# Cross-attention on eight cores: heads of a unit over three PSUM banks, value groups in halves, transposes moved

## The chip, the cores and the metric

One Trainium2 chip, all eight NeuronCores. Every core runs the same program on its own two of the sixteen sequences; no core talks to another. The metric is the device time of the slowest core in microseconds.

## The reference

A cross-attention block with four groups of context tokens, each with its own keys, values and softmax; the results of the four are added.

```python
B, S, C = (16, 128, 320); CA = 512; HEADS = 20; HD = 16
q = heads(x @ to_q_w)
for g in (txt: 77 tokens, obj: 4, oth: 4, ip: 43):
    k, v = heads(ctx[:, g] @ to_k_w[g]), heads(ctx[:, g] @ to_v_w[g])
    out += merge(softmax(q @ k.T / sqrt(HD)) @ v)
out = out @ to_out_w + to_out_b + x
```

All data are float32. "Text" below is the group of 77 tokens, "image" that of 43, "small" the two of 4.

## The kernel before, in words

A core has B = 2 batches of 128 queries. The 20 heads are worked on in five units (UNITS, numbers n = 0 to 4) of four heads; in a unit, j (0, 1) and e (0, 1) name the heads. The order on each engine is the order in which the code is written; engines meet through semaphores alone. TensorE (`pe`) does this:

- 44 warming matmuls, then the query projection (`project_queries`, three chunks of rows xq[0], xq[1], xq[2] of 128, 128 and 64 partitions), then `turn_queries` for three chunks c: transposes of the padded queries into PSUM (`q_at`), which ScalarE and VectorE copy out as `qs`.
- Text keys and image keys (L254, L263) from weights that ScalarE, VectorE and GpSimd have put in head order (`wkh`); the small groups' part (`small_part`, L234) into `ps_p` bank 1, which ScalarE copies to `ks_part` (L513, L515); image values (L274) into `ps_o` bank 0, which ScalarE copies to `vip` (L518) and SyncE then moves into the value matrix `vbd` by DMA; small keys (L269).
- Scores (L290) of units 1 and 0, whose maxima by group VectorE takes (`maxima`, L568 and L570) and writes into `q_pad` as additional key dimensions. `turn_maxima` (L344) transposes these, ScalarE copies them to `qt` (L496), and the turned scores (L297) come out with the maxima taken off and the keys on the partitions.
- ScalarE's `exponentials` (L501) makes pT of a unit from two banks in one instruction of 1024 columns. `value_unit(n, b)` (L354) multiplies by `vbd`: four matmuls, one for each head of batch b, each giving 64 columns of values (16 for each group) and the four sums. Then VectorE's `normalise` (L577, L579) divides, and GpSimd's `sum_groups` (L666, L670) adds the four groups of a unit into `on`; for the last unit VectorE does (`last_sum`, L586).
- `turn_heads` (L359) transposes `on` in three chunks of columns, ScalarE copies to `oT` (L536 to L542), and `output` (L363) multiplies by to_out_w, chunk 1 first, then 0, then 2. VectorE adds input and bias (`result`, L593), SyncE stores.

PSUM has eight banks, named as four tensors of two. The heads of a unit stand in `ps_o`, batch b in bank b, those of unit 4 in `ps_p`. So a value group of unit n and batch b waits for the division of the same batch of unit n - 1, which empties the bank (`o_norm`).

## Time and profile before

| | before |
|---|---|
| median of 2 runs | 59.59 us (59.45 to 59.72) |
| profiled execution | 59.49 us |
| span of its slowest core (core 0) | 57.7 us |
| spans of the eight cores | 55.9 to 57.7 us |
| TensorE busy | 48.2 us (84%) |
| VectorE busy | 25.8 us (45%) |
| ScalarE busy | 16.5 us (29%) |
| GpSimd busy | 15.1 us (26%) |
| bytes moved | 7.93 MB |

All times in the rows are us from the first instruction of the core shown, core 0 unless another is named. A row of the timeline has a start, a duration, the engine (PE matmul, PEld weight load of TensorE, DVE VectorE, ACT ScalarE, POOL GpSimd, SPq SyncE's queue), the line, the operation, what is written and read, and how many. One f32 matmul of the program is two matmul records and two weight loads. Brackets at a row's end give the idle time ahead of it and what ended it. Weight loads run ahead of the matmuls they belong to, so the first load of a group is the best mark for where TensorE begins it.

### The profile page before, as it was taken

To read this page: it belongs to the slowest core of one execution; us is meant where nothing else is said; L and a number is where in the kernel's file an instruction comes from. 1 tells how busy PE (TensorE), PEld (TensorE's weight loads), DVE (VectorE), ACT (ScalarE), POOL (GpSimd) and SP (SyncE) were. 2 spreads that over 40 slices of the span, in tenths; PEclk is the share of its full clock that TensorE was granted. 3 is DMA by queue.
4 is the path that set the end of the run, shared out by engine and by line. 5 is a ranking of instruction groups with operands and counts; after the bars stand their busy time and mean duration, and the time that the engine had idled before them with its cause. 6 is when DMAs were issued, how large, how long until landed. Compare 5 with 4: busy or idle time off the path is not lost.

```text
span 57.7 us, 1110 instructions; the slowest of 8 cores (55.9 to 57.7 us)
## 1 busy us (share of the span) xinstructions
PE 48.2 (84%) x452; PEld 37.0 (64%) x452; DVE 25.8 (45%) x68; ACT 16.5 (29%) x31; POOL 15.1 (26%) x24
## 2 busy tenths in 40 slices
PE   3997989689999769499999999998499299989710
PEld 3995635569999147185447579986498199764200
DVE  2900051629806903029503669808844036853330
ACT  0350003557400210300345587217030942040100
POOL 6991062029830000000000000070071601980000
PEclk9999999999999999999999999999999999999985
DMA  0498999999999999404965100000000000000033
GB/s 0 105 270 153 227 325 335 319 279 312 312 351 313 351 330 351 181 28 85 231 121 195 66 11 6 0 0 0 0 11 0 0 0 0 0 0 0 0 114 114
DMA packets 3116, 7.93 MB, mean 137 GB/s; under 512 B 466, under 2 KB 1256, under 8 KB 3112
## 3 DMA queue, kind: packets, MB, share of 16 engines
q1 hardware_dynamic: 2824, 7.55, 42.8%
q10 hardware_dynamic: 288, 0.33, 2.7%
q8 instruction: 3, 0.05, 0.4%
q14 instruction: 1, 0.01, 0.0%
HBM read 7.44 MB, written 0.33 MB: 135 GB/s over the span
## 4 chain that ended last, share of the span: by engine, by line
PE 51%; DMA 23%; SPq 11%; DVE 4%; ACT 4%; issue 2%
DMA wv<-in_wv 23%; PE ps_o L354 12%; PE ps_s L290 7%; PE ps_t L363 7%; PE ps_o L274 4%; PE ps_p L274 4%; PE ps_t L274 4%; SPq L190 3%; PE ps_p L354 3%; SPq L191 3%; SPq L193 2%; PE ps_p L344 2%; PE ps_t L297 2%; DVE q_pad L568 2%; PE ps_o L234 2%
## 5 line engine op out<-in xcount | busy, mean ns | idle before, releaser
L666 POOL TENSOR_TENSOR oh<-og 128x256 f32<-128x256 f32 x4 | 2.9, 725 | 28.6 <-DVE og L579 28.6
L354 PE MATMUL ps_o<-vbd,pT 128*128 128x128 f32 x64 | 8.5, 281 | 2.2 <-ACT pT L501 1.1
L354 PEld LDWEIGHTS ps_o<-vbd,pT 128*128 128x128 f32 x64 | 7.6, 191 | 2.8 <-ACT pT L501 2.5
L568 DVE TENSOR_REDUCE q_pad<-ps_s 128x8 f32<-128x616 f32 (+1 forms) x8 | 4.9, 654 | 7.4 <-PE ps_s L290 4.8
L290 PEld LDWEIGHTS ps_s<-kx,qs 32*128 32x128 f32 x64 | 3.9, 186 | 2.3 <-issue 1.7
L290 PE MATMUL ps_s<-kx,qs 32*128 32x128 f32 x64 | 4.6, 282 | 0.7 <-ACT vip L518 0.7
L370 PE MATMUL ps_s<-zeros 128*128 128x128 bf16 x44 | 4.4, 293 | 1.0 <-DVE zeros L601 1.0
L501 ACT ACTIVATE pT<-ps_t 128x1024 f32<-128x1024 f32 x4 | 4.1, 1024 | 3.8 <-PE ps_t L297 2.4
L370 PEld LDWEIGHTS ps_s<-zeros 128*128 128x128 bf16 x44 | 4.2, 140 | 1.0 <-DVE zeros L601 1.0
L297 PE MATMUL ps_t<-qt,kx 32*128 32x128 f32 x64 | 4.6, 283 | 0.0
L363 PE MATMUL ps_t<-wo,oT 128*128 128x320 f32 (+1 forms) x12 | 4.1, 458 | 0.5 <-ACT oT L542 0.4
L214 PE MATMUL ps_o<-xq 128*128 128x320 f32 (+1 forms) x12 | 3.8, 449 | 0.8 <-DMA xq<-in_xq 0.8
L689 POOL COPY wkh<-wk 128x256 f32<-128x256 f32 x4 | 3.3, 852 | 3.9 <-DMA wk<-in_wk 3.9
L297 PEld LDWEIGHTS ps_t<-qt,kx 32*128 32x128 f32 x64 | 3.9, 186 | 0.1
L577 DVE RECIPROCAL rz<-ps_o 128x16 f32<-128x16 f32 x8 | 2.0, 253 | 4.1 <-PE ps_o L354 4.1
L254 PE MATMUL ps_t<-cc,wkh 128*128 128x154 f32 x24 | 3.6, 298 | 0.4 <-DVE wkh L599 0.4
L254 PEld LDWEIGHTS ps_t<-cc,wkh 128*128 128x128 f32 x24 | 3.2, 190 | 0.6 <-DVE wkh L599 0.6
L579 DVE TENSOR_TENSOR og<-ps_o,rz 128x256 f32<-128x256 f32 x8 | 3.4, 424 | 0.3
L214 PEld LDWEIGHTS ps_o<-xq 128*128 128x128 f32 (+1 forms) x12 | 2.1, 188 | 2.1 <-DMA xq<-in_xq 1.5
L274 PE MATMUL ps_o<-wv,cc 128*86 128x320 f32 x8 | 2.6, 447 | 0.8 <-DMA wv<-in_wv 0.8
L549 DVE SCALAR_TENSOR_TENSOR kx<-ps_t,half_of,ind 128x240 f32<-128x240 f32 x6 | 2.3, 460 | 2.0 <-PE ps_t L263 2.0
L599 DVE COPY wkh<-wk 128x256 f32<-128x256 f32 x4 | 2.3, 621 | 1.9 <-DMA wk<-in_wk 1.9
(88 smaller groups left out, 73.6 us busy)
## 6 DMA issues: line engine op xcount, KB each, us to landing
wks<-in_wks SPq DMA_DIRECT2D x2, 640.0 KB, 11.1
wv<-in_wv SPq DMA_DIRECT2D x2, 640.0 KB, 13.8
wvs<-in_wvs SPq DMA_DIRECT2D x2, 640.0 KB, 16.3
wk<-in_wk SPq DMA_DIRECT2D x2, 384.0 KB, 9.7
cc<-in_cc SPq DMA_DIRECT2D x1, 512.0 KB, 8.3
wk<-in_wk SPq DMA_DIRECT2D x2, 256.0 KB, 9.1
wo<-in_wo SPq DMA_DIRECT2D x1, 320.0 KB, 3.1
xn<-in_xn SPq DMA_DIRECT2D x1, 320.0 KB, 7.0
```

The costliest lines, as they stand in the source:

```text
L214: mm = nc.tensor.matmul(ps_o[:, b, 0:C], xq[k][:, b * S:(b + 1) * S], xq[k][:, T2:T2 + C], start=(k == 0), stop=(k == 2))
L254: nc.tensor.matmul(key_columns(c, 0, N_TXT), k_weights(0, k, c), cT[:, k, 0:B * N_TXT].rearrange("p (b t) -> p b t", b=B), start=(k == 0), ...
L274: mm = nc.tensor.matmul(to[0:keys.stop - keys.start, 0:C], cT[:, k, keys], w[:, k, :], start=(k == 0), stop=(k == KC - 1))
L290: return nc.tensor.matmul(scores_at(n)[:, j, i * S:(i + 1) * S], qs[c][strip_of(n, j), i, :], kx[strip_of(n, j), e, c, b, :], start=True, ...
L297: return nc.tensor.matmul(turned_scores(n)[:, j, i * S:(i + 1) * S], kx[rows, e, c, b, :], qt[c][rows, i, :], start=True, stop=True)
L354: mm = nc.tensor.matmul(heads_at(n)[:, b * 4 + j * 2 + e, :], pT[:, n, j, e * B + b, :], vbd[:, b, :, h * HD:(h + 1) * HD], start=True, st ...
L363: mm = nc.tensor.matmul(outputs_of(b), oT[0:XC[c], c, b, :], wo[0:XC[c], c, :], start=(c == 1), stop=(c == NC - 1))
L370: nc.tensor.matmul(ps_s[:, 0, 0:128], zeros[:, :], zeros[:, :], start=True, stop=True)
L501: nc.scalar.activation(pT[:, n, :, :, :].rearrange("p j n q -> p (j n q)"), turned_scores(n)[:, :, :].rearrange("p j n -> p (j n)"), ACT.E ...
L568: nc.vector.tensor_reduce(view(q_pad[:, first + g:], (STRIP, 2), (Q_B, EB), (1, 1)), src[:, :, k0:k1], AX_X, ALU.max, negate=True)
L579: nc.vector.tensor_tensor(og[:, n, heads, :, :], heads_at(n)[:, heads, 0:G * HD].rearrange("p j (g d) -> p j g d", g=G), rz[:, n, heads, : ...
L689: nc.gpsimd.tensor_copy(to, of).then_inc(wk_last, 1)
```

## The change

- `heads_at(n, b)`: the head groups, counted n * B + b, go round three banks: `ps_o` bank 0, `ps_o` bank 1, `ps_p` bank 1. A group waits for the division three groups back.
- `value_unit` is made of two `value_half(n, b, j)` of two matmuls; some halves stand apart, around the transposes of maxima and the score batches.
- `exponentials_by_bank`: unit 3's exponential in two instructions of 512 columns. `t_exp_half` tells of the first; the first halves of unit 3 wait for it alone.
- The transposes of maxima (chunk 1) stand after six value matmuls instead of eight, those of chunk 2 ahead of unit 2; unit 2's second batch stands behind the turned scores of units 3 and 4.
- The last transpose (chunk 2, batch 1) stands ahead of both last outputs instead of between them.
- The image values go to `ps_p` bank 1 and the small keys to `ps_o` bank 0, so that the first scores need no `vip_out`; that wait stands behind `text_values(0)`.
- Query transposes: chunk 0 stays ahead of the keys, chunk 1 stands between the two small products, chunk 2 behind them. The copies (ScalarE of chunk 2, VectorE of chunk 1) are moved accordingly.
- The projection takes chunks 0, 2, 1; SyncE fetches xq[1], ScalarE xq[2].

```diff
-        def heads_at(n):
-            bank = ps_p if n == NU - 1 else ps_o
-            return bank[:, :, :].rearrange("p b (h w) -> p (b h) w", w=OW)
+        def heads_at(n, b):
+            bank = (ps_o[:, 0, :], ps_o[:, 1, :], ps_p[:, 1, :])[(n * B + b) % 3]
+            return bank[:, 0:4 * OW].rearrange("p (h w) -> p h w", w=OW)
...
-            sp.dma_start(xq[2][:, :], xq_d[256:C]).then_inc(x_in[2], 16)
+            sp.dma_start(xq[1][:, :], xq_d[128:256]).then_inc(x_in[1], 16)
...
+            def value_half(n, b, j):
+                if n == 3 and j == 0:
+                    pe.wait_ge(t_exp_half, 1)
+                else:
+                    pe.wait_ge(t_exp, n + 1)
+                if n * B + b >= 3:
+                    pe.wait_ge(o_norm, n * B + b - 2)
...
-            for c in range(NC):
-                turn_queries(c)
+            turn_queries(0)
...
                 mm = small_part(g, wks, ps_p[:, 1, :])
+                if g == 0:
+                    turn_queries(1)
             mm.then_inc(ks_done, 1)
+            turn_queries(2)
             pe.wait_ge(w_v[1], 16)
-            values(slice(B * N_TXT, C_W), wv[1], ps_o[:, 0, :], range(2))
             pe.wait_ge(ks_out, 1)
-            pe.wait_ge(qs_out[2], 1)
+            values(slice(B * N_TXT, C_W), wv[1], ps_p[:, 1, :], range(2))
             small_keys()
...
-            pe.wait_ge(vip_out, 1)
             pe.wait_ge(kx_out, 2 * NC + 2)
             scores_of_both(1, 0)
             pe.wait_ge(w_v[0], 16)
             text_values(0, ps_t[:, 0, :])
+            pe.wait_ge(vip_out, 1)
+            pe.wait_ge(qs_out[2], 1)
...
-            for b in range(B):
-                pe.wait_ge(small_out[b], 2)
-                value_unit(0, b)
+            pe.wait_ge(small_out[0], 2)
+            value_unit(0, 0)
+            pe.wait_ge(small_out[1], 2)
+            value_half(0, 1, 0)
             turn_maxima(1)
-            value_unit(1, 0)
+            value_half(0, 1, 1)
+            value_half(1, 0, 0)
             pe.wait_ge(m_out, 2)
             pe.wait_ge(t_exp, 2)
             scores_and_turned(4, 2)
+            value_half(1, 0, 1)
             value_unit(1, 1)
+            turn_maxima(2)
             value_unit(2, 0)
-            turn_maxima(2)
-            value_unit(2, 1)
             pe.wait_ge(m_out, 3)
             pe.wait_ge(t_exp, 3)
             turned_both(3, 4)
-            for b in range(B):
-                value_unit(3, b)
+            value_unit(2, 1)
+            for j in range(2):
+                for b in range(B):
+                    value_half(3, b, j)
...
-            pe.wait_ge(ot_out, 4)
-            output(2, 0)
             pe.wait_ge(o_tail, 2)
             turn_heads(2, 1)
-            pe.wait_ge(ot_out, 5)
-            output(2, 1)
+            for b in range(B):
+                pe.wait_ge(ot_out, 4 + b)
+                output(2, b)
...
+            def exponentials_by_bank(n):
+                act.wait_ge(t_done, n + 1)
+                for j, done in enumerate((t_exp_half, t_exp)):
+                    nc.scalar.activation(pT[:, n, j, :, :].rearrange("p n q -> p (n q)"), turned_scores(n)[:, j, :],
+                                         ACT.Exp, scale=SCALE).then_inc(done, 1)
```

What stands on TensorE in a row between the image keys and the first scores, before (L234 small products, L274 image values, L269 small keys):

```order
7 L263 MATMUL ps_t<-cc,wkh 128x2x48 x12
8 L234 MATMUL ps_p<-wks,cS 32x320 x8
9 L274 MATMUL ps_o<-wv,cc 86x320 x2
10 L269 MATMUL ps_p<-const,ks_part 128x16 x3
11 L274 MATMUL ps_o<-wv,cc 86x320 x2
```

The same place now (L236 small products, L225 query transposes, L276 image values, L271 small keys):

```order
6 L265 MATMUL ps_t<-cc,wkh 128x2x48 x12
7 L236 MATMUL ps_p<-wks,cS 32x320 x4
8 L225 MATMUL ps_s<-ident,q_pad 128x128 x4
9 L236 MATMUL ps_p<-wks,cS 32x320 x4
10 L225 MATMUL ps_p<-ident,q_pad 64x128 x4
11 L276 MATMUL ps_p<-wv,cc 86x320 x2
12 L271 MATMUL ps_o<-const,ks_part 128x16 x3
13 L276 MATMUL ps_p<-wv,cc 86x320 x2
```

Eight query transposes came in between, the small products are in two parts, and the image values write to the bank of the small products.

TensorE from the last normal scores to the first transposes of heads, before (L354 values, L344 transposes of maxima, L297 turned scores, L359 transposes of heads):

```order
53 L354 MATMUL ps_o<-vbd,pT 128x128 x8
54 L344 MATMUL ps_p<-ident,q_pad 128x128 x4
55 L354 MATMUL ps_o<-vbd,pT 128x128 x4
56 L297 MATMUL ps_t<-qt,kx 128x128 x2
...
63 L297 MATMUL ps_s<-qt,kx 128x128 x2
64 L354 MATMUL ps_o<-vbd,pT 128x128 x8
65 L359 MATMUL ps_t<-ident,on 128x128 x2
```

The same place now (L358 values, L346 transposes of maxima, L299 turned scores, L368 transposes of heads):

```order
56 L358 MATMUL ps_p<-vbd,pT 128x128 x2
57 L358 MATMUL ps_o<-vbd,pT 128x128 x4
58 L346 MATMUL ps_p<-ident,q_pad 128x128 x4
59 L358 MATMUL ps_o<-vbd,pT 128x128 x4
60 L299 MATMUL ps_t<-qt,kx 128x128 x2
...
67 L299 MATMUL ps_s<-qt,kx 128x128 x2
68 L358 MATMUL ps_p<-vbd,pT 128x128 x4
69 L358 MATMUL ps_o<-vbd,pT 128x128 x8
70 L368 MATMUL ps_t<-ident,on 128x128 x2
```

Ahead of the transposes of maxima stand six value matmuls, of units 1, instead of eight of units 1 and 2; behind the turned scores stand twelve instead of eight, the first four of unit 2.

The last instructions of TensorE, before (L363 outputs, L359 transposes of heads):

```order
72 L363 MATMUL ps_t<-wo,oT 128x320 x3
73 L359 MATMUL ps_o<-ident,on 64x128
74 L363 MATMUL ps_t<-wo,oT 128x320
```

And now (L372 outputs, L368 transposes):

```order
77 L372 MATMUL ps_t<-wo,oT 128x320 x2
78 L368 MATMUL ps_o<-ident,on 64x128
79 L372 MATMUL ps_t<-wo,oT 128x320 x2
```

One output changed places with the transpose.

## Rows read from the trace of the kernel before

**Rows 1.** The cores view: span and mean granted clock of the slowest core

```profile
core 0: 57.7 us, clock 0.984
```

**Rows 2.** The chain that ended last, in order of time: start, length, what

```profile
7.46 13.15 DMA wv<-in_wv
```

**Rows 3.** Windows: from and to, length, busy us of engines, PEclk, DMA share, GB/s

```profile
core 0: us, PE busy (x) PEld busy (x) DVE busy (x) ACT busy (x) POOL busy (x), PEclk, DMA share, GB/s
4.50:20.50 16.00, 13.77 (x103) 10.61 (x101) 7.16 (x21) 4.56 (x11) 4.75 (x9) 1.00 0.98 300
24.40:34.60 10.20, 10.20 (x135) 6.39 (x135) 4.87 (x11) 3.78 (x7) 0.00 (x0) 1.00 0.42 105
```

**Rows 4.** Timeline from the weights in heads to the first scores

```profile
12.65 1.16 DVE L599 COPY wkh<-wk 128x256 f32<-128x256 f32 x2 [1.58 <-DMA wk<-in_wk]
...
18.56 1.28 PE L234 MATMUL ps_p<-wks,cS 128*32 128x320 f32 x16
...
20.19 0.27 ACT L515 ACTIVATE ks_part<-ps_p 128x128 f32<-128x128 f32 x1
...
20.66 1.31 PE L274 MATMUL ps_o<-wv,cc 128*86 128x320 f32 x4 [0.82 <-DMA wv<-in_wv]
...
24.41 0.38 PE L290 MATMUL ps_s<-kx,qs 32*128 32x128 f32 x2 [0.73 <-ACT vip L518]
```

**Rows 5.** Timeline: weight loads of the second small product, then of scores

```profile
28.86 0.70 PEld L234 LDWEIGHTS ps_o<-wvs,cS 128*32 128x32 f32 x16 [0.17 <-issue]
...
30.07 0.19 PEld L290 LDWEIGHTS ps_s<-kx,qs 32*128 32x128 f32 x2 [0.52 <-ACT qt L496]
```

**Rows 6.** Timeline of the units: weight loads, and what they wait for

```profile
34.59 1.86 PEld L354 LDWEIGHTS ps_o<-vbd,pT 128*128 128x128 f32 x16
...
37.90 0.19 PEld L290 LDWEIGHTS ps_s<-kx,qs 32*128 32x128 f32 x2
...
39.00 0.97 PEld L354 LDWEIGHTS ps_o<-vbd,pT 128*128 128x128 f32 x8
...
40.24 0.21 DVE L570 TENSOR_REDUCE q_pad<-ps_s 128x16 f32<-128x64 f32 x1
...
41.20 0.97 PEld L354 LDWEIGHTS ps_o<-vbd,pT 128*128 128x128 f32 x8 [1.23 <-ACT pT L501]
...
42.08 0.47 PEld L344 LDWEIGHTS ps_p<-ident,q_pad 128*128 128x128 f32 x4
...
42.83 0.59 ACT L496 ACTIVATE qt<-ps_p 64x512 f32<-64x512 f32 x1 [2.64 <-PE ps_p L344]
43.61 0.19 PEld L297 LDWEIGHTS ps_t<-qt,kx 32*128 32x128 f32 x2
...
44.82 1.02 ACT L501 ACTIVATE pT<-ps_t 128x1024 f32<-128x1024 f32 x1 [1.40 <-PE ps_s L297]
...
45.90 1.86 PEld L354 LDWEIGHTS ps_o<-vbd,pT 128*128 128x128 f32 x16 [1.30 <-ACT pT L501]
```

**Rows 7.** Timeline of the sums and the tail

```profile
42.52 0.97 PEld L354 LDWEIGHTS ps_o<-vbd,pT 128*128 128x128 f32 x8
...
45.31 0.46 POOL L670 TENSOR_TENSOR on<-oh 128x128 f32<-128x128 f32 x1
...
49.71 1.13 PEld L354 LDWEIGHTS ps_p<-vbd,pT 128*128 128x128 f32 x8
...
50.76 0.14 PEld L359 LDWEIGHTS ps_s<-ident,on 128*128 128x128 f32 x1
...
51.51 2.08 PE L363 MATMUL ps_t<-wo,oT 128*128 128x320 f32 x6
51.82 0.58 DVE L586 TENSOR_REDUCE on<-og 128x64 f32<-128x256 f32 x1
52.78 0.29 PEld L363 LDWEIGHTS ps_t<-wo,oT 64*128 64x128 f32 x2 [0.44 <-issue]
53.51 0.11 PEld L359 LDWEIGHTS ps_o<-ident,on 128*64 128x64 f32 x1 [0.44 <-issue]
...
54.17 0.29 PEld L363 LDWEIGHTS ps_t<-wo,oT 64*128 64x128 f32 x2 [0.55 <-ACT oT L542]
```

More of the change, by code:

```diff
@@ L214, in project_queries @@
                 mm = nc.tensor.matmul(ps_o[:, b, 0:C], xq[k][:, b * S:(b + 1) * S], xq[k][:, T2:T2 + C],
-                                      start=(k == 0), stop=(k == 2))
-                if k == 2:
+                                      start=(k == 0), stop=(k == 1))
+                if k == 1:
                     mm.then_inc(q_done[b], 1)
@@ L345, in turn_maxima @@
                 mm.then_inc(m_done, 1)
+            def value_half(n, b, j):
[5 more added lines that the diff above has]
+                    pe.wait_ge(o_norm, n * B + b - 2)
+                for e in range(2):
+                    h = head_of(n, j, e)
+                    mm = nc.tensor.matmul(heads_at(n, b)[:, j * 2 + e, :], pT[:, n, j, e * B + b, :],
+                                          vbd[:, b, :, h * HD:(h + 1) * HD], start=True, stop=True)
+                if j == 1:
+                    mm.then_inc(pv_done, 1)
             def value_unit(n, b):
[L348 to L350 removed]
                 for j in range(2):
[L352 to L356 removed]
+                    value_half(n, b, j)
             def turn_heads(c, b):
@@ L370, in _ @@
                 nc.tensor.matmul(ps_s[:, 0, 0:128], zeros[:, :], zeros[:, :], start=True, stop=True)
-            for k in range(3):
+            for k in (0, 2, 1):
                 pe.wait_ge(x_in[k], 16)
@@ L532, in _ @@
             maxima_out(2)
-            exponentials(3)
+            exponentials_by_bank(3)
             exponentials(4)
```

34 lines of the change are left out of this document (14 added, 20 removed).

## Prediction

> **What bounds the kernel now.** I read the cores first [rows 1]: the slowest spans 57.7 us, and the profiled execution took 59.49 us, so 1.8 us lie around the span. The median of the runs shown is 59.59 us, 0.10 above it; the sum below is made against 59.49. Next the chain that ended last [rows 2]: until 20.6 us it hangs on the stream of inputs, whose last needed piece, the image value weights, lands 13.15 us after its issue. In the windows [rows 3] the same stretch moves 300 GB/s at a DMA share of 0.98, so nothing that TensorE does before 20.6 us counts unless it ends after that. Behind it the chain is TensorE, which in 24.4 to 34.6 us is busy for all of 10.20 us at a granted clock of 1.00 (2.4 GHz). The reader is to look for the few places where it isn't busy. There are four behind the stream. (1) Before the first scores it waits 0.73 us for ScalarE's copy of the image values [rows 4]. (2) Weight loads stop after the value unit (1,1): that group starts at 39.00, four matmuls take 0.89, the next starts at 41.20, so 1.31 us are lost. (3) After the last turned scores, started at 43.61 and loaded in 1.10 as those of 37.90 were, the loads stop until 45.90: 1.19 us. (4) In the tail, the second output of the last chunk starts at 54.17, where the six matmul records before it began at 51.51 [rows 7].
>
> **Prices on TensorE**, as steps from one weight load to the next. Each f32 matmul is two records; 16 loads in 1.86, the last of 0.19, are (1.86 - 0.19) / 15 = 0.111 apart, so a value matmul takes 0.2225. Four transposes take 42.52 - 42.08 = 0.44. Values after values or transposes cost no gap; a change from values to scores costs 0.21: 34.59 plus eight values, four transposes and four values is 37.70, and the scores start at 37.90. A batch of 16 score matmuls takes 1.10 [rows 6].
>
> **Part 1, start and keys.** Two of three query transposes leave the place ahead of the keys and stand in and behind the two small key products. Ahead of the keys they save nothing on core 0, since the keys wait there for weights in heads, which VectorE begins to copy at 12.65 when they land [rows 4]. Behind the keys they do cost. Before, the small products start at 18.56 and end at 19.84, and ScalarE's copy of them ends at 20.46. Splitting the 16 records in two puts 0.44 of transposes between them, the 0.17 of idle that stands ahead of such a batch, and a second drain: the batch at 28.86 loads weights for 0.70 but lets the next work in only at 30.07, 0.51 later [rows 5]. So ks_done moves by 0.44 at least and 0.44 + 0.17 + 0.51 = 1.12 at most; I take 0.9, since the drain overlaps the next load in part. The image values now share a PSUM bank with those products and wait for that copy: 19.84 + 0.9 + 0.62 + 0.05 = 21.41 instead of 20.66. **Loss 0.75 (0.29 to 0.97).** On a core where weights land earlier than on core 0 the keys end earlier, and less of it shows; where the small products have 1 us or more of slack before the stream, none.
>
> Gone is wait (1): the image values are now in a bank which the first scores don't write, so the scores follow the values directly. What was queued behind that wait was every later TensorE step. ScalarE's copy (0.43) then lies beside the scores and text values, and the transfer of it starts as late as before. **Gain 0.73.** VectorE's query copy, moved behind the keys, lies beside the image values (VectorE's next work of before waits for the small keys anyhow). Net of part 1: **about 0 (-0.24 to +0.44)**.
>
> The query inputs change queues: SyncE's now carries the 128-partition chunk (295 KB) and ScalarE's the 64-partition one (147 KB). The bytes ahead of the value weights in SyncE's queue grow by 147 KB. I take 0, as the engines are shared and nearly full [rows 3]; the bound is 147 KB at 300 GB/s, 0.49 us later for all that follows, or as much earlier. The Trainium skill, DMA: Bandwidth & Descriptors, section Issuing engines are not separate DMA queues, says that all issuing engines end up on the same 16 DMA engines and only the issue time differs: by that rule this move is worth 0, by a queue that is itself the limit 0.49.
>
> **Part 2, values [rows 6].** In times of before (shift of part 1 left out). From 34.59 six value matmuls run to 35.93. The transposes of maxima stand there now; their maxima end on VectorE 2.55 after the first load of their scores, as 37.90 to 40.45 shows; those scores began at 34.59 - 1.10 = 33.49, so at 36.04. About 0.17 is lost: 36.10 to 36.54. Four more matmuls to 37.43, scores of (4,2) at 37.64, to 38.74. Before they began at 37.90. ScalarE's exponential 2 ends by 39.9, VectorE's maxima (4) at 40.45 - 0.26 = 40.19. TensorE does six matmuls (half of (1,0), all of (1,1)) to 40.08. **Wait (2) is gone here**, because the third transposes come next, not unit (2,0), whose bank had to be emptied first; they wait for the maxima until 40.25. They end at 40.69, unit (2,0) at 41.58; it needs exponential 2 and an emptying that was over at about 38. Turned scores of units 3 and 4 start at 41.58 + 0.21 = 41.79 (43.61 before), as ScalarE's copy of the transposes, which ended 1.34 after their first load before (42.08 to 43.42), is done at 41.59 too. They end at 42.89.
>
> **Wait (3)**: unit (2,1) fills 42.89 to 43.78 while ScalarE makes the first half exponential. That half begins 1.21 after the turned scores' start, as 44.82 did after 43.61, at 43.00. Its length isn't in the trace: between half of 1.024 and all of it. Half plus something fixed, 0.6, ends at 43.6, before 43.78, so it costs nothing; a full 1.02 would cost 0.24. The four halves of unit 3 run to 45.56, the second exponential being done at about 44.2. Then something new is late: the transposes of finished heads wait for GpSimd's sum of unit 2. Before, that sum ended 3.25 after the load of (2,1), 42.52 to 45.77 [rows 7]. Now 42.89 + 3.25 = 46.14, and with 0.08 to reach TensorE 46.22: **0.66 lost**. From there to the second set of transposes it is as before: 45.90 plus eight values is 47.68, and to 50.76 that was 3.08, so 49.30 now. Check by idle time: 1.31 + 1.19 removed, 0.17 + 0.17 + 0.66 come in, 1.50 remain; 50.76 - 49.30 is 1.46. **Gain 1.46.**
>
> **Part 3, tail [rows 7].** Before: transposes 50.76, first output 51.51, third output 52.78, the last transpose 53.51, the last output 54.17 because it waits for ScalarE's copy of that transpose. Now: transposes 49.30, first output 50.05; the place of the third output, 51.32, takes the last transpose. Its input is VectorE's last sum, which ended 2.69 after the load of (4,1) at 49.71; now 48.25 + 2.69 = 50.94, in time. The transpose costs 0.11 to 0.2, the output of batch 0 starts at 51.5 and takes 0.73, as 52.78 to 53.51. ScalarE's copy lies beside it. Last output at 52.2: **54.17 - 52.2 = 1.97 in all for parts 2 and 3**, 0.5 of it here. The two results now leave 0.7 apart instead of 1.4; their transfers may overlap a little, 0 to 0.2.
>
> **Sum.** 59.49 + 0.02 (part 1) - 1.97 = **57.5 us**, a span of 55.7. Against the median it would be 57.6; a core that isn't slowed in part 1 gains up to 2.7, which pulls the other way. Own range 57.0 to 57.9.
>
> **Rivals.**
> *A better start.* The split of the small products hides on the slowest core too, as it must where the stream comes late relative to the keys. Then 0.73 is gained whole: 59.49 - 0.73 - 1.97 = 56.8. For it: VectorE copies early on other cores. Against: on core 0 only 0.82 us separate 19.84 from 20.66, and the added work with the copy is 1.57.
> *A later stream.* The query chunk in SyncE's queue pushes everything back by 0.49: 58.0. For it: until the stream is at its full rate, two queues may fetch more than one. Against: a DMA share of 0.98 leaves little to win.
> *The rotation moves the waits only.* VectorE's emptying, or the sums behind it, come later than I have them, and half of the idle time of 2.50 stays: gain 0.25 + 0.5, so 58.7. For it: one such wait (0.66) is already in my sum. Against: VectorE has slack of over 1 us at each emptying that gates a bank.
> *Slower.* TensorE gets its lower level (1.2 GHz) because it now works without rests from 20.6 to 52 us. It decides the other way once the doubled work eats 1.97 + 1.2: about 3.2 us of full-speed work done at 1.2 GHz, a stretch of 6.4 us, gives 60.7. Against: 10.20 of 10.20 us busy were already granted 1.00 [rows 3], and mean clock is 0.984 [rows 1], with the fall at the end.
>
> **How the numbers follow.** About 2% (under 58.4, over 60.8) is what a measurement of this kernel can tell from no change. Forecast 57.0 to 57.9: 0.60. Better start, 56.4 to 57.0: 0.15. Later stream, 57.9 to 58.4: 0.12. Waits only moved, 58.4 to 59.3: 0.10. Slower: 0.03. The range is 56.5 to 58.4, which leaves the last two and a rim of the second. Faster by over 2% is the first three, 0.87; within 2% 0.10; slower 0.03.
>
> **What would show it.** Right: no wait ahead of the first scores; small products spread over 2.2 us instead of 1.28 with image values 0.6 to 0.7 behind their end; no gap over 0.3 between 34 and 45 us; one of 0.5 to 0.8 ahead of the transposes of heads, ended by GpSimd; last output 2.2 us after the first. Wrong: image values that still wait for their weights on the slowest core (part 1 too dear), a value group that waits for VectorE's product (rotation), a wait for the half exponential, or weights that land at 21 us or later.

## The result, and the profile after

| | before | changed |
|---|---|---|
| median in one comparison | 61.98 us of 10 runs (59.23 to 65.08) | 56.52 us of 11 runs (56.35 to 57.56) |
| profiled execution | 59.49 us | 56.78 us |
| span of the slowest core | 57.7 us (core 0) | 55.0 us (core 1) |
| spans of the eight cores | 55.9 to 57.7 us | 53.0 to 55.0 us |

The changed kernel is faster: the ratio of the times is 0.949 (95% interval 0.9425 to 0.9552). Six of the ten runs of the kernel before were in a slower state, in which mostly some cores show a lower granted clock; that is why its median there stands above 59.59, and the ratio and every time given below leave such runs out. Applied to 59.59 the ratio is a gain of 3.05 us (2.67 to 3.43). The forecast was 57.5.

The cores view of the changed kernel, then the first lines of its page; they answer to [rows 1] and to the table of before:

```profile
core 0: 53.6 us, clock 1.000
core 1: 55.0 us, clock 1.000
```

```profile
PE 48.5 (88%) x452; PEld 37.1 (67%) x452; DVE 25.7 (47%) x68; ACT 16.6 (30%) x32; POOL 15.0 (27%) x24
```

TensorE does as much as before (48.5 against 48.2 us) in a span that is 2.7 shorter. The chain that ended last still begins with the stream, now on another core (start, length, what), against [rows 2]:

```profile
7.02 13.98 DMA wv<-in_wv
...
44.38 0.74 POOL oh L686
```

GpSimd is new in it. The windows of [rows 3], on core 1 of the changed kernel:

```profile
4.50:20.50 16.00, 14.30 (x103) 10.61 (x101) 7.15 (x21) 3.91 (x10) 4.72 (x9) 1.00 0.97 298
24.40:34.60 10.20, 10.20 (x133) 6.38 (x129) 5.25 (x12) 4.17 (x9) 0.00 (x0) 1.00 0.57 105
```

The stream is unchanged (0.97 and 298 GB/s against 0.98 and 300), and TensorE was granted 1.00, its 2.4 GHz level, in both.

The rest is read best by landmarks on TensorE, the first weight load of each group. From the start of the image values on, they are the same within 0.02 us on all eight cores of a kernel wherever the granted clock stays at 1.00 (only the stretch behind the last addition varies more, 2.20 to 2.29), which makes differences of 0.05 us readable. Lengths in us:

| stretch | before | changed | gain | forecast |
|---|---|---|---|---|
| image values to first scores | 3.72 | 2.95 | 0.77 | 0.73 |
| first scores to value group (0, 0) | 10.21 | 10.19 | 0.02 | 0 |
| to the first transposes of heads | 13.09 | 11.51 | 1.58 | 1.46 with the next |
| to the second transposes of heads | 3.08 | 3.03 | 0.05 | |
| to the end of the last addition | 4.75 | 4.00 | 0.75 | 0.51 |
| to the end of the span | 2.21 | 2.25 | -0.04 | 0 |
| sum | 37.06 | 33.93 | 3.13 | 2.70 |
| start of the image values, slowest core | 20.66 | 21.04 | -0.38 | -0.75 |

**The start.** The timeline of core 1 of the changed kernel (start, duration, engine, line, operation, idle time ahead), against [rows 4]:

```profile
18.02 0.16 PEld L236 LDWEIGHTS ps_p<-wks,cS 128*32 128x32 f32 x8
18.70 0.42 PEld L225 LDWEIGHTS ps_s<-ident,q_pad 128*128 128x128 f32 x4 [0.52 <-issue]
19.29 0.16 PEld L236 LDWEIGHTS ps_p<-wks,cS 128*32 128x32 f32 x8 [0.17 <-issue]
19.96 0.36 PEld L225 LDWEIGHTS ps_p<-ident,q_pad 128*64 128x64 f32 x4 [0.52 <-issue]
...
20.38 0.27 ACT L534 ACTIVATE ks_part<-ps_p 128x128 f32<-128x128 f32 x1
...
21.04 0.77 PEld L276 LDWEIGHTS ps_p<-wv,cc 128*86 128x86 f32 x4 [0.72 <-DMA wv<-in_wv]
...
23.99 0.38 PE L292 MATMUL ps_s<-kx,qs 32*128 32x128 f32 x2
```

The small products are split as forecast: a drain of 0.52 behind each half (0.51 in [rows 5]), 0.17 behind the transposes. The copy is done 2.63 after the products' start (before it was 1.90, 18.56 to 20.46), so the split costs it 0.73. But core 1 does not wait for it: the copy is over at 20.65, the weights come at 21.04. On core 0 of the changed kernel it is the other way round:

```profile
16.93 0.75 PE L236 MATMUL ps_p<-wks,cS 128*32 128x320 f32 x8
...
19.70 1.28 PE L276 MATMUL ps_p<-wv,cc 128*86 128x320 f32 x4 [0.21 <-ACT ks_part L534]
```

There the copy ends 0.11 before the next weight load, as on five other cores; each of them is earlier than core 1. The wait ahead of the first scores is gone: their first matmul stands 1.24 behind the first load of the last image values (22.75 to 23.99), and the profile names no other engine for it.

**The units.** Weight loads on the same core, against [rows 6] (L358 values, L346 transposes of maxima, L292 and L299 scores), with ScalarE's half exponentials:

```profile
34.18 1.42 PEld L358 LDWEIGHTS ps_o<-vbd,pT 128*128 128x128 f32 x12
35.71 0.42 PEld L346 LDWEIGHTS ps_p<-ident,q_pad 128*128 128x128 f32 x4
...
37.19 0.19 PEld L292 LDWEIGHTS ps_s<-kx,qs 32*128 32x128 f32 x2
...
38.73 0.97 PEld L358 LDWEIGHTS ps_o<-vbd,pT 128*128 128x128 f32 x8
39.80 0.42 PEld L346 LDWEIGHTS ps_p<-ident,q_pad 128*128 128x128 f32 x4
40.19 0.97 PEld L358 LDWEIGHTS ps_o<-vbd,pT 128*128 128x128 f32 x8
41.28 0.19 PEld L299 LDWEIGHTS ps_t<-qt,kx 32*128 32x128 f32 x2
...
42.39 0.97 PEld L358 LDWEIGHTS ps_p<-vbd,pT 128*128 128x128 f32 x8
43.27 1.87 PEld L358 LDWEIGHTS ps_o<-vbd,pT 128*128 128x128 f32 x16
45.69 0.20 PEld L368 LDWEIGHTS ps_t<-ident,on 128*128 128x128 f32 x2 [0.55 <-POOL on L690]
```

```profile
42.49 1.08 ACT L516 ACTIVATE pT<-ps_t 128x512 f32<-128x512 f32 x2 [1.40 <-PE ps_s L299]
```

Twelve loads from 34.18 are over at 34.18 + 12 x 0.111 = 35.51 and the transposes come at 35.71: 0.2 lost, and as much again before 39.80. The 24 loads from 42.39 run without a rest to 45.05, and then 0.64 are lost on GpSimd. Both losses were in the sum (0.17 twice, 0.66). The two half exponentials fit in beside them.

**The tail**, weight loads of core 1, against [rows 7] (L372 outputs, L368 transposes):

```profile
48.72 0.14 PEld L368 LDWEIGHTS ps_s<-ident,on 128*128 128x128 f32 x1
...
49.47 0.84 PEld L372 LDWEIGHTS ps_t<-wo,oT 128*128 128x128 f32 x4 [0.42 <-ACT oT L559]
50.42 0.11 PEld L368 LDWEIGHTS ps_o<-ident,on 128*64 128x64 f32 x1
50.85 0.83 PEld L372 LDWEIGHTS ps_t<-wo,oT 64*128 64x128 f32 x4 [0.32 <-issue]
...
51.70 1.03 DVE L613 TENSOR_TENSOR res<-ps_t,xb 128x320 f32<-128x320 f32 x2 [1.32 <-PE ps_t L372]
```

The last row is VectorE's: the additions of the last two outputs, now 0.54 apart. Before they were 1.39 apart, 53.62 and 55.01 (core 0 of the kernel before):

```profile
55.01 0.49 DVE L593 TENSOR_TENSOR res<-ps_t,xb 128x320 f32<-128x320 f32 x1 [0.90 <-PE ps_t L363]
```

The last transpose starts 0.95 behind the first output of chunk 0, not 1.27. VectorE's sum for it, 49.78 to 50.37, is just in time. Before, the output at that place had its input ready (ScalarE's copy, on core 0 of the kernel before), and its load still came after 0.44 of idle, at 52.78 [rows 7]:

```profile
51.51 0.26 ACT L542 ACTIVATE oT<-ps_s 64x128 f32<-64x128 f32 x1
```

The projection offers a likely reason. Its chunks have 128, 64 and 128 partitions in their new order, and the same 0.44 stands at each change between them (weight loads of core 1, changed kernel):

```profile
6.63 0.83 PEld L216 LDWEIGHTS ps_o<-xq 64*128 64x128 f32 x4 [0.44 <-issue]
7.91 0.84 PEld L216 LDWEIGHTS ps_o<-xq 128*128 128x128 f32 x4 [0.44 <-issue]
```

In the tail the weights of outputs of chunk 2 have 64 partitions, all others 128. Before, the partitions went 128, 64, 128, 64: three changes, with 0.44, 0.44 and 0.55 of idle, of which the last is also a wait for ScalarE's copy. Now they go 128, 128, 64: one change, with 0.32. No run separates this from the copy that is now covered, so it is a reading of the rows and not shown by an experiment.

### The profile page after: what moved, and what is told of

The parts are those of the page before. It is cut to its first block, busy times and chain, and to the rows that moved or that the text cites. A ratio compares the mean times of both kernels' runs of the same rounds, so it can differ in the third digit from the quotient of the medians.

```text
span 55.0 us, 1119 instructions; the slowest of 8 cores (53.0 to 55.0 us)
## 1 busy us (share of the span) xinstructions
PE 48.5 (88%) x452; PEld 37.1 (67%) x452; DVE 25.7 (47%) x68; ACT 16.6 (30%) x32; POOL 15.0 (27%) x24
## 4 chain that ended last, share of the span: by engine, by line
PE 52%; DMA 25%; SPq 11%; POOL 2%; DVE 2%; issue 1%; ACT 1%
DMA wv<-in_wv 25%; PE ps_p L276 9%; PE ps_o L358 8%; PE ps_s L292 7%; PE ps_t L372 7%; PE ps_p L358 6%; PE ps_t L276 4%; SPq L193 3%; PE ps_p L346 3%; SPq L195 3%; SPq L192 3%; PE ps_t L299 2%; PE ps_o L236 2%; POOL oh L686 1%; PE ps_o L271 1%
## 5 line engine op out<-in xcount | busy, mean ns | idle before, releaser
L358 PE MATMUL ps_o<-vbd,pT 128*128 128x128 f32 x56 | 7.3, 277 | 0.0
L358 PEld LDWEIGHTS ps_o<-vbd,pT 128*128 128x128 f32 x56 | 6.8, 192 | 0.3
L276 PE MATMUL ps_p<-wv,cc 128*86 128x320 f32 (+1 forms) x16 | 5.1, 444 | 0.5 <-DMA wv<-in_wv 0.5
L292 PEld LDWEIGHTS ps_s<-kx,qs 32*128 32x128 f32 x64 | 3.9, 186 | 1.6 <-issue 0.9
L292 PE MATMUL ps_s<-kx,qs 32*128 32x128 f32 x64 | 4.6, 283 | 0.0
L299 PE MATMUL ps_t<-qt,kx 32*128 32x128 f32 x64 | 4.6, 283 | 0.0
L372 PE MATMUL ps_t<-wo,oT 128*128 128x320 f32 (+1 forms) x12 | 3.9, 449 | 0.1
L299 PEld LDWEIGHTS ps_t<-qt,kx 32*128 32x128 f32 x64 | 3.9, 186 | 0.1
L521 ACT ACTIVATE pT<-ps_t 128x1024 f32<-128x1024 f32 x3 | 3.1, 1024 | 2.4 <-PE ps_t L299 2.4
L276 PEld LDWEIGHTS ps_p<-wv,cc 128*86 128x86 f32 (+1 forms) x16 | 2.2, 151 | 2.0 <-DMA wv<-in_wv 0.7
L358 PE MATMUL ps_p<-vbd,pT 128*128 128x128 f32 x24 | 3.5, 284 | 0.0
L358 PEld LDWEIGHTS ps_p<-vbd,pT 128*128 128x128 f32 x24 | 3.0, 191 | 0.2
```

Source lines behind the costliest of these rows:

```text
L276: mm = nc.tensor.matmul(to[0:keys.stop - keys.start, 0:C], cT[:, k, keys], w[:, k, :], start=(k == 0), stop=(k == KC - 1))
L292: return nc.tensor.matmul(scores_at(n)[:, j, i * S:(i + 1) * S], qs[c][strip_of(n, j), i, :], kx[strip_of(n, j), e, c, b, :], start=True, ...
L299: return nc.tensor.matmul(turned_scores(n)[:, j, i * S:(i + 1) * S], kx[rows, e, c, b, :], qt[c][rows, i, :], start=True, stop=True)
L358: mm = nc.tensor.matmul(heads_at(n, b)[:, j * 2 + e, :], pT[:, n, j, e * B + b, :], vbd[:, b, :, h * HD:(h + 1) * HD], start=True, stop=True)
L372: mm = nc.tensor.matmul(outputs_of(b), oT[0:XC[c], c, b, :], wo[0:XC[c], c, :], start=(c == 1), stop=(c == NC - 1))
L521: nc.scalar.activation(pT[:, n, :, :, :].rearrange("p j n q -> p (j n q)"), turned_scores(n)[:, :, :].rearrange("p j n -> p (j n)"), ACT.E ...
```

## The experiments

Each expectation names its own theories. Landmark lengths are compared, since they are alike on all cores; times of different chips are compared only through the kernel before, whose times were 60.05 and 60.17 in the first set (a_turns_ahead, b_xq_back, c_one_exp, f_order_back), 59.8 to 60.57 in the second (after_again, e_heads_later, g_banks_only, h_tail_filled) and 58.9 to 59.78 in the third (d_tail_back, i_start_only, k_turns_thrice, l_both).

### What made the units faster: banks, halves or order

**f_order_back**: three banks and the half exponential stay, the order of before comes back.

```diff
-            value_half(0, 1, 0)
+            value_unit(0, 1)
             turn_maxima(1)
-            value_half(0, 1, 1)
-            value_half(1, 0, 0)
+            value_unit(1, 0)
...
-            value_half(1, 0, 1)
             value_unit(1, 1)
-            turn_maxima(2)
             value_unit(2, 0)
+            turn_maxima(2)
+            value_unit(2, 1)
...
-            value_unit(2, 1)
-            for j in range(2):
-                for b in range(B):
-                    value_half(3, b, j)
+            for b in range(B):
+                value_unit(3, b)
```

> The changed kernel with three banks for the heads kept, but the value groups, the transposes of maxima and the turned scores in the order of before. Theory A (the gain in the values comes from the order, the banks only permit it): of the two stops of the weight loads (1.31 and 1.19 us before), the one ahead of unit 2 shrinks only to the end of exponential 2 (about 0.3 us less than before, 1.0 left), the one ahead of unit 3 stays at 1.19: time 1.3 us above the changed kernel, about 57.9. Rival (the bank is what was waited for, as the trace's releaser says): the first stop goes almost wholly, time about 57.1.

Measured: 56.97 to 57.65 us (four runs). From value group (0, 0) to the first transposes of heads 11.75, against 11.51 in the changed kernel and 13.09 before; with the next stretch (3.08 for 3.03) the order is worth 0.29. Its weight loads on core 0:

```profile
39.04 0.97 PEld L358 LDWEIGHTS ps_o<-vbd,pT 128*128 128x128 f32 x8
40.28 0.97 PEld L358 LDWEIGHTS ps_o<-vbd,pT 128*128 128x128 f32 x8 [0.27 <-ACT pT L518]
...
44.55 1.90 PEld L358 LDWEIGHTS ps_o<-vbd,pT 128*128 128x128 f32 x16 [0.87 <-ACT pT L513]
```

In the order of before, wait (2) has shrunk from 1.23 [rows 6] to 0.27: what held unit (2, 0) had been its bank. The trace of before put the 1.23 down to ScalarE's exponential, but two rows of its own say otherwise (timeline of ScalarE and VectorE on core 0 of the kernel before):

```profile
39.16 1.02 ACT L501 ACTIVATE pT<-ps_t 128x1024 f32<-128x1024 f32 x1 [1.46 <-PE ps_t L297]
```

```profile
40.66 0.42 DVE L579 TENSOR_TENSOR og<-ps_o,rz 128x256 f32<-128x256 f32 x1
```

The exponential was over at 40.18, the division that empties the bank at 41.08, and the values started at 41.20. So the theory that the order brings most of this gain falls. (The expectation has the releaser wrong: the trace named the exponential, not the bank.)

**g_banks_only**: as f_order_back, and unit 3's exponential is one instruction again.

```diff
             def value_half(n, b, j):
-                if n == 3 and j == 0:
-                    pe.wait_ge(t_exp_half, 1)
-                else:
-                    pe.wait_ge(t_exp, n + 1)
+                pe.wait_ge(t_exp, n + 1)
...
-            exponentials_by_bank(3)
+            exponentials(3)
```

> The changed kernel with three banks, but the order of values of before and unit 3's exponential in one instruction (so of the value part only the banks are changed). With the order back alone the stretch from the first value load to the transposes of heads took 11.75 us, against 13.09 before and 11.51 in the changed kernel. Theory A (the halves of the exponential matter where nothing else covers it): 12.17, as turned scores start to unit 3 goes from 1.87 back to 2.29; so banks 0.92, halves 0.42, order 0.24 in that sequence. Rival (the halves are worth nothing anywhere, as one exponential in the changed order left 11.51): 11.75.

Measured: 58.17 and 57.95 us, ratio to before 0.965 (0.9375 to 0.9921). The stretch is 12.13 on all cores (12.14 on some), and the wait ahead of unit (2, 0) is 0.27 again, so the 1.23 fell to it by the banks alone. Its weight loads on core 0:

```profile
44.06 1.86 PEld L355 LDWEIGHTS ps_o<-vbd,pT 128*128 128x128 f32 x16 [1.30 <-ACT pT L515]
45.84 0.25 PEld L365 LDWEIGHTS ps_t<-ident,on 128*128 128x128 f32 x2
```

The three steps follow: banks 13.09 - 12.13 = 0.96, the half exponential 12.13 - 11.75 = 0.38 (the wait ahead of unit 3 goes from 1.30 to 0.87), the order 0.24 and 0.05 more behind.

**c_one_exp**: the changed kernel with one exponential for unit 3, the two edits just shown and no others.

> The changed kernel with unit 3's exponential in one instruction of 1024 columns and all its value halves waiting for it. Theory A: unit (2,1) covers 0.89 us of 1.21 + 1.02, so unit 3 starts about 0.5 us later than in the changed kernel; but the transposes of heads wait 0.4 to 0.6 us for GpSimd there anyhow, so nearly all of it is hidden: time within 0.2 us of 56.5. Rival (the halves are worth their 0.5 us): 57.0.

Measured: the same 11.51 as with halves. Weight loads of its core 0:

```profile
41.72 0.97 PEld L355 LDWEIGHTS ps_p<-vbd,pT 128*128 128x128 f32 x8
42.90 1.86 PEld L355 LDWEIGHTS ps_o<-vbd,pT 128*128 128x128 f32 x16 [0.21 <-ACT pT L518]
45.01 0.20 PEld L365 LDWEIGHTS ps_t<-ident,on 128*128 128x128 f32 x2 [0.26 <-POOL on L687]
```

A wait for the exponential appears (0.21), and the wait for GpSimd shrinks from 0.55 to 0.26: GpSimd's sum still sets when the transposes come. In the new order the halves are worth nothing, in the old one 0.38. So the shares of halves and order depend on which is added first. With one exponential the order takes the stretch from 12.13 to 11.51 and is worth 0.62 and the 0.05 behind; only the sum of the two, 0.67, does not depend on it. The new order with two banks was not run. The kernel's times (58.62 to 59.02) can't be set beside the others, as in each of these runs one core was at a mean clock of 0.970 and a span of 56.8 us or more (one is shown at the end).

### The tail

**d_tail_back**: the last transpose stands between the last outputs again.

```diff
+            pe.wait_ge(ot_out, 4)
+            output(2, 0)
             pe.wait_ge(o_tail, 2)
             turn_heads(2, 1)
-            for b in range(B):
-                pe.wait_ge(ot_out, 4 + b)
-                output(2, b)
+            pe.wait_ge(ot_out, 5)
+            output(2, 1)
```

> The changed kernel with the last transpose between the last two outputs again. Theory A (the tail's gain is that swap alone, 0.75 us as the traces of before and after differ, not the 0.5 of the prediction): second transposes of heads to the last addition 4.75 us instead of 4.00 on every core, everything else as in the changed kernel. Rival (part of the 0.75 comes from the moved bank of one transposed chunk or from the last sum being earlier): 4.5 or less.

Measured: 57.56 us in one run; from the second transposes of heads to the last addition 4.75, against 4.00, everything ahead of it unchanged. Its weight loads on core 0:

```profile
50.73 0.29 PEld L372 LDWEIGHTS ps_t<-wo,oT 64*128 64x128 f32 x2 [0.44 <-issue]
51.46 0.11 PEld L368 LDWEIGHTS ps_o<-ident,on 128*64 128x64 f32 x1 [0.44 <-issue]
52.12 0.29 PEld L372 LDWEIGHTS ps_t<-wo,oT 64*128 64x128 f32 x2 [0.55 <-ACT oT L563]
```

Three pauses of 0.44, 0.44 and 0.55 instead of one of 0.32. The one exchanged step is worth 0.75 in the landmarks.

### The start

**i_start_only**: the kernel before with part 1 of the prediction alone (start and keys, and the queues).

```diff
-            for c in range(NC):
-                turn_queries(c)
+            turn_queries(0)
...
                 mm = small_part(g, wks, ps_p[:, 1, :])
+                if g == 0:
+                    turn_queries(1)
...
-            values(slice(B * N_TXT, C_W), wv[1], ps_o[:, 0, :], range(2))
             pe.wait_ge(ks_out, 1)
-            pe.wait_ge(qs_out[2], 1)
+            values(slice(B * N_TXT, C_W), wv[1], ps_p[:, 1, :], range(2))
...
-            pe.wait_ge(vip_out, 1)
             pe.wait_ge(kx_out, 2 * NC + 2)
...
+            pe.wait_ge(vip_out, 1)
+            pe.wait_ge(qs_out[2], 1)
```

The bank of the small keys, the moved copies and the swapped query chunks are in it too.

> The kernel before with part 1 alone: query transposes around the small products, image values and small keys in other banks, the first scores without the wait for the vip copy, the query chunks on swapped queues. Theory A (the prediction's sum): the gain of 0.73 at the first scores is taken back by the split, time as before within 0.3 us. Theory B (the slowest core waits for the stream, so the split is hidden there): image values to scores falls from 3.72 to 2.95 us on every core, small products to image values rises to 2.74 at least, and the time falls by 0.6 to 0.8 us (ratio to before near 0.988).

Measured: 58.64 to 59.44 us, ratio 0.993 (0.9875 to 0.9993), so a gain of 0.4 us (0.04 to 0.75), between the two theories. The image values to the first scores are 2.95 on the seven cores that kept their clock, so 0.77 is gained behind the stream and, by the time, about half of it is lost ahead. Both limits are to be seen in its weight loads, the stream's on core 0 (first fence) and the copy's on core 7 (second):

```profile
21.53 0.77 PEld L274 LDWEIGHTS ps_p<-wv,cc 128*86 128x86 f32 x4 [1.73 <-DMA wv<-in_wv]
```

```profile
17.92 0.16 PEld L234 LDWEIGHTS ps_p<-wks,cS 128*32 128x32 f32 x8
...
20.66 0.77 PEld L274 LDWEIGHTS ps_p<-wv,cc 128*86 128x86 f32 x4 [0.45 <-issue]
```

**a_turns_ahead**: all query transposes ahead of the keys again, with their copies; the rest as changed.

```diff
-            turn_queries(0)
+            for c in range(NC):
+                turn_queries(c)
...
-                if g == 0:
-                    turn_queries(1)
             mm.then_inc(ks_done, 1)
-            turn_queries(2)
...
+            turned_out(2)
             act.wait_ge(ks_done, 1)
...
-            turned_out(2)
             act.wait_ge(vip_done, 1)
```

> The changed kernel with the query transposes (and the two copies of them) put back ahead of the keys; the image values still share a bank with the small products and the first scores still need no vip copy. Theory A (the prediction's step: splitting the small products costs up to 0.75 us on the slowest core): small product starts to image values falls from 2.77 us (core 0 after) to about 1.9, and the time falls by 0.5 to 0.7 us, to about 55.9. Theory B (the slowest core of most executions waits for the input stream, so the split is hidden there): the segment shortens just as much, but the time stays within 0.3 us of 56.5, because the value weights land when they do; on some cores the keys start up to 1 us later than after and the small products end no earlier.

Measured: 56.72 and 56.76 us. On this chip the changed kernel, at 0.949 of the 60.1 of the kernel before, would take 57.0, so going back gained about 0.3 (against the two runs of b_xq_back below, 0.2). The 0.5 to 0.7 of theory A is not seen; with two runs, nothing and 0.3 can't be told apart. Small products and image values now are 2.0 to 2.1 apart on five cores, but on the slowest the stream decides (core 0, the copy and the weight load):

```profile
20.20 0.27 ACT L533 ACTIVATE ks_part<-ps_p 128x128 f32<-128x128 f32 x1
21.02 0.77 PEld L276 LDWEIGHTS ps_p<-wv,cc 128*86 128x86 f32 x4 [1.75 <-DMA wv<-in_wv]
```

**k_turns_thrice**: the four transposes between the small products are made three times over, which adds work and changes no result.

```diff
-                        mm = nc.tensor.transpose(q_at[c][:, n * S:(n + 1) * S], padded_queries(e, b, c, XC[c]), ident[:, :])
+                        for _ in range(3 if c == 1 else 1):
+                            mm = nc.tensor.transpose(q_at[c][:, n * S:(n + 1) * S], padded_queries(e, b, c, XC[c]), ident[:, :])
```

> The changed kernel with the four query transposes between the small products done three times (0.9 us more of work there, same result). From the small products to the image values at least 3.6 us on every core instead of 2.74. Theory A (each us put there costs a us): time 0.9 us above the changed kernel. Theory B (the slowest core has slack): what the latest cores had between copy and image values is used up first; that was 0.11 to 1.0 us on the latest core of the four profiles of kernels with this start, so the time rises by 0.4 to 0.8 us, less than 0.9.

Measured: 57.84 and 57.28 us, ratio 0.970 (0.9508 to 0.9891). Small products to image values grew from 2.74 to 3.62, 0.88, on all eight cores, and all then waited for the copy. The ratio of the changed kernel on this chip's 59.6 would be 56.6, so 0.7 to 1.3 were lost, and by the interval at least 0.1. The two theories lay too near each other for this; the two runs suggest that little slack is left behind the split, and no more than that.

**b_xq_back**: the two query chunks go back to their old queues and order, the rest as changed.

```diff
-            sp.dma_start(xq[1][:, :], xq_d[128:256]).then_inc(x_in[1], 16)
+            sp.dma_start(xq[2][:, :], xq_d[256:C]).then_inc(x_in[2], 16)
...
-            for k in (0, 2, 1):
+            for k in range(3):
...
-            act.dma_start(xq[2][:, :], xq_d[256:C]).then_inc(x_in[2], 16)
+            act.dma_start(xq[1][:, :], xq_d[128:256]).then_inc(x_in[1], 16)
```

> The changed kernel with the query chunks back on their old queues and in the old order. Theory A (queue choice doesn't move the stream): value weights land as after, time 56.5 within 0.3. Rival (the stream comes earlier because of the swap, which is why the measured gain is 1 us larger than forecast): value weights land about 0.3 to 0.5 us later and the time rises to about 56.9.

Measured: 57.06 and 56.77 us, beside 56.72 and 56.76 of a_turns_ahead on the same chip; image values start at 19.4 to 21.3, in the changed kernel at 19.1 to 21.0. An effect of 0.3 or more is not seen; one of 0.1 could not be. With the rule that the prediction draws on (the Trainium skill, DMA: Bandwidth & Descriptors, section Issuing engines are not separate DMA queues) these runs agree.

### A better version

**after_again**: the changed kernel on the second chip.

> The changed kernel once more, beside the variants of this group. Both theories: from the first load of the image values to the end 33.9 us on every core (2.95 to the scores, 10.19 to the values, 11.51 to the first transposes of heads, 3.03 to the second ones, 4.00 to the last addition, 2.25 after); time 56.5, the rest of the spread being when the value weights land.

Measured: 56.96 and 56.89 us, landmarks as in the table.

**e_heads_later**: unit (4, 0) goes ahead of the wait for GpSimd, (4, 1) ahead of the first outputs.

```diff
                     value_half(3, b, j)
+            value_unit(4, 0)
             pe.wait_ge(o_sum, 3)
...
-            value_unit(4, 0)
+            value_unit(4, 1)
...
-            value_unit(4, 1)
             pe.wait_ge(o_sum, 4)
```

> The changed kernel with unit (4,0) ahead of the wait for GpSimd's sum and of the first transposes of heads, and unit (4,1) in the place of (4,0) ahead of the first outputs. Theory A (the 0.64 us ahead of those transposes is a wait for GpSimd that value work can fill): from the first value load to the second transposes of heads 13.9 to 14.1 us instead of 14.54; the last additions by VectorE come earlier too, nothing new waits; time 0.5 lower than the changed kernel. Rival (the wait only moves to the second transposes, which need GpSimd's sum of unit 3): that sum ends 13.4 after the first value load, so it can't reach beyond 13.5 and the gain is the same.

Measured: 56.66 and 56.75 us, ratio 0.942 (0.9166 to 0.9681). From value group (0, 0) to the second transposes 13.80 for 14.54, so the 0.64 of wait is gone and some more; 0.16 comes back in the tail (4.16), leaving 0.58. In the time 0.2 of it shows (the changed kernel had 56.96 and 56.89 on this chip); in the profiled execution the products of the slowest core began at 18.76 and its image values at 21.50, bound by the copy, as on six of the eight cores. A late start can hide such a gain in two runs; that it did is not shown.

**h_tail_filled**: as e_heads_later, and one ready output of chunk 1 fills the place behind the second transposes, with the last transpose one output earlier.

```diff
-            for b in range(B):
-                output(1, b)
-            value_unit(4, 1)
+            output(1, 0)
             pe.wait_ge(o_sum, 4)
...
-            for b in range(B):
-                pe.wait_ge(ot_out, 2 + b)
-                output(0, b)
+            output(1, 1)
+            pe.wait_ge(ot_out, 2)
+            output(0, 0)
             pe.wait_ge(o_tail, 2)
             turn_heads(2, 1)
+            pe.wait_ge(ot_out, 3)
+            output(0, 1)
```

> As e_heads_later, and in the tail one output of chunk 1 stands behind the second transposes of heads, so that it covers ScalarE's copies, and the last transpose stands one output earlier. Theory A (0.75 us from the second transposes to the first output behind them and 0.43 around the last transpose are latencies that TensorE work can cover): from the first value load to the last addition 17.5 us instead of 18.54, time about 1.0 us under the changed kernel, 55.5. Rival (GpSimd's sum of unit 3 or VectorE's last sum gates the tail): 18.0 or more, time 56.0.

Measured: 55.9, 56.21 and 56.36 us, ratio to before 0.933 (0.9163 to 0.95). From value group (0, 0) to the last addition 17.55 against 18.54. Weight loads of core 1:

```profile
46.52 0.25 PEld L368 LDWEIGHTS ps_t<-ident,on 128*128 128x128 f32 x2
...
48.22 0.14 PEld L368 LDWEIGHTS ps_s<-ident,on 128*128 128x128 f32 x1 [0.29 <-POOL on L691]
...
48.50 0.84 PEld L372 LDWEIGHTS ps_t<-wo,oT 128*128 128x128 f32 x4
...
50.43 0.83 PEld L372 LDWEIGHTS ps_t<-wo,oT 64*128 64x128 f32 x4 [0.44 <-ACT oT L563]
```

TensorE no longer waits ahead of the first transposes of heads (46.52); 0.29 are left at the second ones. The wait of 0.42 for ScalarE's first copy in the tail is filled by the ready output at 48.50; a wait of 0.44 for the copy ahead of the last outputs has come in. It beats both kernels: the changed one had 56.96 and 56.89 on the same chip, 0.5 to 1.1 more in two and three runs, where the landmarks say 0.99.

**l_both**: h_tail_filled with the query transposes ahead of the keys, as in a_turns_ahead; both diffs are shown above.

> The tail of h_tail_filled together with the query transposes ahead of the keys. Theory B (the start of the image values on the slowest core is the stream): the time is that of h_tail_filled, about 0.9 to 1.0 us under the changed kernel. Rival (in executions where the stream is early the split binds, and going back gains): 0.2 us or more under h_tail_filled.

Measured: 56.01 and 55.75 us, landmarks behind the stream as in h_tail_filled. That is 0.94 of the kernel before on its chip (about 59.6), where h_tail_filled had 0.933 on another; whether the transposes' place gives anything stays open.

## Why the prediction was right or wrong

The direction was right and the size too small: 57.5 forecast, 56.5 measured, below the prediction's own range (57.0 to 57.9) and at the lower end of the wider one (56.5 to 58.4). On the profiled executions it is 57.54 against 56.78. The landmarks give 0.37 at the start, 0.04 ahead of the scores, 0.02 behind them, 0.17 in the units and 0.24 in the tail, less 0.04 at the end, together 0.80; the 0.04 over the 0.76 are rounding and time outside the span. The largest term that failed is the loss at the start, then the tail.

**Start of the image values: "Loss 0.75" was too dear.** The split was priced nearly right (0.73 later for the copy, 0.9 forecast, and 2.74 from products to image values, 2.85 forecast). What failed was to add it to core 0 as it was in one profile, where products began at 18.56 and weights came at 20.66. Which limit holds differs from core to core and execution to execution: in the changed kernel core 1 starts at 21.04 by its weights, while the copies of six cores decide there and cost nothing. The trace so bears the prediction's own sign of part 1 too dear: image values that still wait for their weights on the slowest core. i_start_only gives the mean effect: 0.77 less 0.40 is a loss of 0.37 (0.02 to 0.73). The changed kernel itself gives less: its landmarks behind the start gain 3.13 and its time 3.05 (2.67 to 3.43), so 0.1 was lost at the start, by the interval at most 0.46. Going back in a_turns_ahead was worth about 0.3. All three lie below 0.75. The rival "a better start" (56.8) named this mechanism and came nearest, but its full 0.73 lies at the far end of i_start_only's interval. How much of the split shows on average, between nothing and 0.5, stays open.

**First scores: right.** 0.73 forecast, 0.77 measured. **Queue swap: right**, nothing that could be measured (b_xq_back), so "a later stream" falls.

**Values: the size nearly right, the reason wrong.** The new waits came as forecast: 0.2 twice for 0.17, and GpSimd's sum 3.26 after the load of its unit (42.39 to 45.65; 3.25 forecast), 0.64 lost for 0.66. In all 1.63 for 1.46, most of the rest from batches that follow each other more closely (scores to turned scores 4.09 measured, 4.15 forecast) and the 0.05 behind. But the step "Wait (2) is gone here, because the third transposes come next" knew of the bank and credited the order. f_order_back and g_banks_only have the old order, and the wait is 0.27. The bank did it: 0.96 of the gain is the third bank, and 0.67 halves and order together. And "unit (2,1) fills 42.89 to 43.78 while ScalarE makes the first half exponential" gave the half a use that it doesn't have: c_one_exp shows the same 11.51 without it, because GpSimd's sum comes later than anything it speeds up. Its length was estimated well (0.6; 0.60 measured).

**Tail: "0.5 of it here" was mis-sized.** It is 0.75, by the landmarks of the changed kernel and of d_tail_back. The forecast kept the 0.44 of idle ahead of the place of the third output, gave the transpose 0.18 and put 0.7 between the last outputs. The transpose went in 0.32 earlier, the output behind it came after 0.43, and the additions of the last outputs are 0.54 apart: 0.32 - 0.25 + 0.16 is 0.23 of the missing 0.24.

**The rivals.** "The rotation moves the waits only" falls: 1.63 of 2.50 stayed gained. The lower clock didn't come: both windows above were granted 1.00. "A later stream" had one of its signs, weights that landed at 21.00 on core 1, but b_xq_back with the old queues has image values that start as late.

With part 1 at 0.4 (i_start_only), the units at 1.63, the tail at 0.75 and the end at -0.04 the sum is 2.74, inside the measured 2.67 to 3.43. Why the central 3.05 lies above it stays open; the interval of i_start_only alone, 0.04 to 0.75, covers the difference.

## What to carry to other kernels

A wait that the profile puts down to one engine may belong to a resource that the group before it holds: when causes (bank, order, halves) are changed together, take each back alone before crediting one, and expect shares that depend on which went first where two of them cover the same wait. Where a kernel starts behind a stream of inputs, added work ahead of the stream's end is better priced over all cores and several executions than on the slowest core of one profile, since the slowest core may be another one next time. A split instruction or a reordering is worth only what the latest producer behind it leaves over; here that was GpSimd's sum, which made the half exponential worth nothing, while ready work moved ahead of the wait for it took 0.58 us off the landmarks.

## What the runs showed of the hardware

**A stretch at half clock in a busy kernel.** In c_one_exp one core was slower than the others, 57.1 us against 53.4 to 54.9. Windows of that core, core 7 (columns as in [rows 3]):

```profile
11.00:14.00 3.00, 1.46 (x9) 1.23 (x10) 1.15 (x2) 1.38 (x3) 1.12 (x2) 1.00 1.00 328
14.00:17.50 3.50, 3.50 (x16) 3.50 (x15) 1.16 (x3) 0.74 (x2) 2.06 (x3) 0.51 0.99 320
```

TensorE had waited 0.94 and 1.54 us for weights in head order in 10 to 13.3 us, and was at 0.51, the 1.2 GHz level, from about 14.0 to 17.5 although busy for all of it; after that it was granted 1.00 again. The same happened in the profile of i_start_only (core 1, 24 to 28 us, granted 0.50, 4.00 of 4.00 busy), with a span of 60.4; there TensorE had been busy for 1.25 of the 3.00 us from 18 to 21. On core 0 of that profile it was busy for 2.07 of the same 3.00 us, and was granted 1.00 up to 32 us. Why on these cores and not on others isn't settled.

**The landing of one and the same piece varies more than the effects studied.** The image value weights were the last piece that the chain waits for. In the kernel before all eight cores waited for them, and started on them from 18.81 to 20.66 us, 1.85 apart. The landmarks behind it repeat within 0.02 us.

**A batch in tiles of 32 columns pays its drain each time.** 0.52 of idle weight loads stood behind each half of the small products and 0.17 behind the transposes between them; where such a batch is in one piece, 0.51 stood behind it once [rows 5]. The Trainium skill, TensorEngine Tiling (Array Packing), section Key Properties, says that a change of the tiling mode drains TensorE; the rows of the 32-column tiles agree, and put 0.52 us on it here. From 128 to 64 columns no such idle shows: the loads of the outputs in the tail end at 50.31, and that of the 128*64 transpose starts at 50.42.

**ScalarE's half exponential.** The two of 512 columns took 1.08 together, ending 0.05 later than one of 1024 would have (the next begins 0.97 after their start, in c_one_exp 0.92). The Trainium skill, ScalarE: Activation LUTs, section What ACT_TABLE_LOAD costs, gives 186 ns and 0.833 ns per element for an ACTIVATE with immediate scale and bias. An estimate from these figures is 0.61 us for 512 columns and 1.04 for 1024; the trace has 0.60 and 1.02, so it agrees.
